# Rotary sine products split between GpSimd and VectorE, and a new order of small steps in a six-layer local-attention kernel

**Trace summary.** How to read it: one execution, slowest core, us unless ns; L and a number is a source line. 1 busy time by engine, 2 the same in 40 slices (tenths; PEclk the granted TensorE clock), 3 DMA queues, 4 the chain that set the end, 5 groups by cost and what they waited for, 6 DMA issues and landing times.

```text
span 2429.3 us, 95689 instructions
## 1 busy us (share of the span) xinstructions
PE 1936.4 (80%) x44564; PEld 1141.7 (47%) x44592; DVE 1208.2 (50%) x1390; ACT 1025.7 (42%) x1377; POOL 1461.8 (60%) x825
## 2 busy tenths in 40 slices
PE   1899885688788888887887897779878878888875
PEld 0444443444454554545544454445444545454542
DVE  2444544354655455554545564545465546555532
ACT  0434542434444444453444444434444444444431
POOL 3222215666787667694657875767767578658430
PEclk9957987899899889998999999999999999988986
DMA  4000002435343443534353535344434444343431
GB/s 118 1 1 2 2 1 62 93 75 116 82 106 79 96 111 77 112 82 103 70 115 77 113 73 115 91 95 95 99 86 104 90 91 107 86 96 81 90 76 32
DMA packets 105759, 194.45 MB, mean 80 GB/s; under 512 B 18580, under 2 KB 43538, under 8 KB 98194
## 3 DMA queue, kind: packets, MB, share of 16 engines
q1 hardware_dynamic: 105362, 188.32, 34.4%
HBM read 177.55 MB, written 4.46 MB: 75 GB/s over the span
## 4 chain that ended last, share of the span: by engine, by line
PE 52%; DVE 13%; issue 11%; POOL 11%; DMA 6%; ACT 5%; SPq 1%; ACTq 0%; POOLq 0%; DVEq 0%
PE bank L990 7%; PE ring L973 5%; PE bank L895 5%; DVE swapped L1479 5%; DMA r_all<-r_rows 4%; PE bank L872 3%; POOL swapped L589 3%; PE ring L687 3%; PE bank L1021 3%; DVE rot L1482 3%; POOL o_feat L599 3%; PE bank L791 2%; POOL rot L592 2%; PE ring L689 2%; PE ring L688 2%
## 5 line engine op out<-in xcount | busy, mean ns | idle before, releaser
L589 POOL TENSOR_TENSOR swapped<-swapped,tab_sb 128x1024 f32<-128x1024 f32 x192 | 462.6, 2409 | 526.9 <-DVE rot L1482 518.8
L592 POOL TENSOR_TENSOR rot<-rot,swapped 128x1024 f32<-128x1024 f32 x192 | 476.1, 2480 | 15.1
L1489 DVE SCALAR_TENSOR_TENSOR rot<-r_all,rot 128x2048 f32<-128x2048 f32 x96 | 232.0, 2417 | 389.0 <-DMA r_all<-r_rows 388.2
L1205 ACT ACTIVATE sq<-swapped 128x1024 f32<-128x1024 f32 x192 | 203.0, 1058 | 522.0 <-DVE swapped L1479 344.5
L895 PE MATMUL bank<-wv_sb,x_tok 128*32 128x128 f32 x6144 | 237.8, 295 | 114.9 <-ACT x_tok L1213 62.3
L895 PEld LDWEIGHTS bank<-wv_sb,x_tok 128*32 128x32 f32 x6144 | 175.5, 118 | 197.5 <-issue 103.9
L1479 DVE STREAM_SHUFFLE swapped<-ring 128x1024 f32<-128x1024 f32 x192 | 253.5, 1320 | 0.4
L599 POOL TENSOR_TENSOR o_feat<-o_feat,inv_all 128x1024 f32<-128x1024 f32 x96 | 226.5, 2381 | 40.2 <-DMA inv_all<-inv_rows 40.2
L973 PE MATMUL ring<-probs,v_sb 32*64 32x64 f32 (+1 forms) x12288 | 169.7, 238 | 78.5 <-issue 78.1
L1482 DVE TENSOR_TENSOR rot<-ring,tab_sb 128x1024 f32<-128x1024 f32 x192 | 231.5, 1206 | 0.0
L687 PE MATMUL ring<-xs_parts,w_hi 128*128 128x512 f32 x384 | 189.7, 494 | 29.5 <-DVE rot L1482 18.8
(11 more groups left out here) (149 smaller groups left out, 2964.9 us busy)
## 6 DMA issues: line engine op xcount, KB each, us to landing
r_all<-r_rows SPq DMA_DIRECT2D x192, 512.0 KB, 6.7
inv_all<-inv_rows SPq DMA_DIRECT2D x96, 512.0 KB, 6.3
tab_sb<-in_rotary SPq DMA_DIRECT2D x6, 1024.0 KB, 7.7
w_raw<-in_L_ffn_Wqkv SPq DMA_DIRECT2D x48, 128.0 KB, 6.4
wv_sb<-in_L_ffn_Wqkv SPq DMA_DIRECT2D x12, 256.0 KB, 7.9
wo_sb<-in_L_ffn_Wo SPq DMA_DIRECT2D x6, 512.0 KB, 8.9
x_tok<-state SPq DMA_DIRECT2D x24, 128.0 KB, 6.3
x_tok<-state SPq DMA_DIRECT2D x24, 127.8 KB, 6.6
```

What stands on the lines that cost most here:

```text
L589: pool.tensor_tensor(part, part, sin, ALU.mult).then_inc(s_sin, 1)
L592: pool.tensor_tensor(dst, dst, part, ALU.add).then_inc(s_rot, 1)
L1489: dve.scalar_tensor_tensor(out=dst, in0=r_all[:, c, :, :], scalar=NORM_CAP, in1=dst, op0=ALU.min, op1=ALU.mult).then_inc(s_fin, 1)
```

**Starting point.**

| | before |
| --- | --- |
| median of 3 runs (lowest, highest) | 2435.15 us (2424.35, 2445.74) |
| profiled execution: time, span | 2431.11 us, 2429.3 us |
| granted TensorE clock, mean | 0.904 |
| TensorE matmul busy | 1936.4 us (80%) |
| TensorE weight load busy | 1141.7 us (47%) |
| GpSimd busy | 1461.8 us (60%) |
| VectorE busy | 1208.2 us (50%) |
| ScalarE busy | 1025.7 us (42%) |

**Task.**

```python
for i in range(6):
    x = attn_layer(shift_tokens(x), Wqkv[i], q_scale[i], k_scale[i], Wo[i]) + x
    x = ffn_layer(shift_tokens(x), ...) + x

def attn_layer(x, Wqkv, qs, ksc, Wo):
    q, k, v = split heads of x @ Wqkv            # 16 heads of 64
    q = l2norm(q) * qs
    k = l2norm(k) * ksc
    q = q * cos * scale + rotate_half(q) * sin * scale
    k = k * cos * inv + rotate_half(k) * sin * inv
    sim = einsum(q, keys of own and previous window) * 8, masked
    out = softmax(sim) @ v                        # per window
    return out @ Wo

def ffn_layer(x, g, bln, W1, b1, W2, b2):
    xn = (x - mean) / sqrt(var + 1e-5) * g + bln
    a, gate = split(xn @ W1 + b1)
    return a * gelu(gate) @ W2 + b2
```

**Change tried.**

`add` on GpSimd multiplies by the sines for pairs 0 and 1 only; a new VectorE function `sines` does it for pairs 2 and 3, called after the fourth `rope` of a half, and has a semaphore of its own. `scale_out` moves from behind pair 0 to behind pair 1. On TensorE the steps `var`, `value_tile` 2 and 3, `norm2` 1 and `sum_probs` change places, and on ScalarE `max_rows`, both `exps`, `squares` 2, `rnorm` and `value_out` 2 and 3. The operations, their shapes and their number stay the same.

```diff
--- before.py
+++ after.py
@@ -294,7 +294,8 @@
         s_p = sem("qk_projected")
         s_sq = sem("qk_squared")
         s_sw = sem("halves_swapped")
-        s_sin = sem("swapped_times_sin")
+        s_sin = sem("first_swapped_times_sin")
+        s_sin2 = sem("last_swapped_times_sin")
         s_cos = sem("qk_times_cos")
         s_rot = sem("qk_rotated")
         s_n2 = sem("norm2")
@@ -580,14 +581,19 @@
                 one.then_inc(s_w, 1)
 
             def add(m, par, i):
-                l = m // (PAIRS * SEQS)
-                sin = tab_sb[:, (l % 2) * 4 * TOK + 2 * TOK:(l % 2) * 4 * TOK + 4 * TOK].rearrange("p (i t) -> p i t", i=2)
                 part, dst = swapped[m % 2][:], rot[:, par, i, :, :]
-                if m % (PAIRS * SEQS) == 0:
-                    pool.wait_ge(s_tab, l + 1)
-                pool.wait_ge(s_sq, m + 1)
-                pool.tensor_tensor(part, part, sin, ALU.mult).then_inc(s_sin, 1)
-                pool.wait_ge(s_sin, m + 1)
+                done = 2 * (m // GROUP) + i % 2 + 1
+                if i < 2:
+                    l = m // (PAIRS * SEQS)
+                    at = (l % 2) * 4 * TOK + 2 * TOK
+                    if m % (PAIRS * SEQS) == 0:
+                        pool.wait_ge(s_tab, l + 1)
+                    pool.wait_ge(s_sq, m + 1)
+                    pool.tensor_tensor(part, part, tab_sb[:, at:at + 2 * TOK].rearrange("p (i t) -> p i t", i=2), ALU.mult
+                                       ).then_inc(s_sin, 1)
+                    pool.wait_ge(s_sin, done)
+                else:
+                    pool.wait_ge(s_sin2, done)
                 pool.wait_ge(s_cos, m + 1)
                 pool.tensor_tensor(dst, dst, part, ALU.add).then_inc(s_rot, 1)
 
@@ -638,7 +644,7 @@
                         if s == SEQS - 1 and not last:
                             pool.wait_ge(s_p, PAIRS * g + 4 * a + i + 1)
                             split_pair(l + 1, 4 * a + i)
-                        if i == 0 and not (first and s == 0 and a == 0):
+                        if i == 1 and not (first and s == 0 and a == 0):
                             scale_out(n - 1, g, 1 - a)
                         if s == 1 and a == 1 and i == 0:
                             split_w1(l, 1 - par)
@@ -964,6 +970,7 @@
             def attend_local(n, a, e):
                 if e == 0:
                     pe.wait_ge(s_ve, 4 * (n + 1))
+                    pe.wait_ge(s_e, 2 * n + 2)
                 for j in range(e, BLOCKS, 2):
                     at, wide_ = WINDOW * j, queries(j, e)
                     for pair in range(GROUP):
@@ -1049,29 +1056,29 @@
                     max_scores(n, a, 1)
                     if not end:
                         value_tile(gn, an, parn, 1)
-                    step("", "var")
                     if not end:
                         project(gn, an, parn, 2)
                     turn_max(n, end)
-                    step("v1", "")
+                    step("v1", "var")
                     turned_scores(n, a, 0)
                     step("v2", "")
                     if not end:
                         norm2(n + 1, 0)
                         project(gn, an, parn, 3)
+                    turned_scores(n, a, 1)
+                    if not end:
                         value_tile(gn, an, parn, 2)
-                    turned_scores(n, a, 1)
+                    step("down", "g0")
                     if not end:
                         norm2(n + 1, 1)
-                    step("down", "g0")
-                    if not end:
-                        value_tile(gn, an, parn, 3)
                     if a == 0:
                         mine.get("wo0", nothing)()
                     else:
                         mine.get("g1", nothing)()
+                    if not end:
+                        value_tile(gn, an, parn, 3)
+                    attend_local(n, a, 0)
                     sum_probs(n, end)
-                    attend_local(n, a, 0)
                     if a == 0:
                         mine.get("wo1", nothing)()
                     else:
@@ -1302,22 +1309,22 @@
                     if not end:
                         squares(n + 1, 1)
                         value_out(n + 1, 1 - a, 1)
+                    max_rows(n)
                     step("", "rstd")
-                    max_rows(n)
-                    if not end:
+                    exps(n, 0)
+                    if not end:
+                        rnorm(2 * n + 2)
                         squares(n + 1, 2)
-                    exps(n, 0)
-                    if not end:
-                        rnorm(2 * n + 2)
                         squares(n + 1, 3)
+                    exps(n, 1)
+                    if not end:
                         value_out(n + 1, 1 - a, 2)
-                    exps(n, 1)
+                    step("", "g0")
                     if not end:
                         rnorm(2 * n + 3)
-                    step("", "g0")
+                    step("", "g1")
                     if not end:
                         value_out(n + 1, 1 - a, 3)
-                    step("", "g1")
                     invert_sums(n)
                     step("", "g2")
 
@@ -1482,6 +1489,13 @@
                 dve.tensor_tensor(rot[:, a, i, :, :].rearrange("p a t -> p (a t)"), both,
                                   tab_sb[:, at:at + 2 * TOK], ALU.mult).then_inc(s_cos, 1)
 
+            def sines(g, a, i):
+                m = 8 * g + 4 * a + i
+                at = ((g // SEQS) % 2) * 4 * TOK
+                part = swapped[m % 2][:].rearrange("p a t -> p (a t)")
+                dve.wait_ge(s_sq, m + 1)
+                dve.tensor_tensor(part, part, tab_sb[:, at + 2 * TOK:at + 4 * TOK], ALU.mult).then_inc(s_sin2, 1)
+
             def final(n, a, c):
                 dve.wait_ge(s_rb[c], 32 * (n + 1))
                 dve.wait_ge(s_rot, 4 * n + 2 * c + 2)
@@ -1573,6 +1587,8 @@
                     step("p2", "")
                     if not end:
                         rope(gn, an, 3)
+                        sines(gn, an, 2)
+                        sines(gn, an, 3)
                     step("residual", "")
                     if not end:
                         final(n + 1, 1 - a, 0)
@@ -1586,6 +1602,8 @@
             dve.memset(x_shift[HALF:P, :, 0:1], 0.0).then_inc(f_x, 1)
             for i in range(4):
                 rope(0, 0, i)
+            sines(0, 0, 2)
+            sines(0, 0, 3)
             final(0, 0, 0)
             body(0, new=False, old=False)
             body(1, old=False)
```

More of the change, by code:

```diff
@@ L1061, in body @@
                         project(gn, an, parn, 3)
-                        value_tile(gn, an, parn, 2)
                     turned_scores(n, a, 1)
                     if not end:
-                        norm2(n + 1, 1)
+                        value_tile(gn, an, parn, 2)
                     step("down", "g0")
                     if not end:
-                        value_tile(gn, an, parn, 3)
+                        norm2(n + 1, 1)
                     if a == 0:
@@ L1304, in body @@
                         value_out(n + 1, 1 - a, 1)
+                    max_rows(n)
                     step("", "rstd")
-                    max_rows(n)
-                    if not end:
-                        squares(n + 1, 2)
                     exps(n, 0)
@@ L1311, in body @@
                         rnorm(2 * n + 2)
+                        squares(n + 1, 2)
                         squares(n + 1, 3)
-                        value_out(n + 1, 1 - a, 2)
                     exps(n, 1)
                     if not end:
-                        rnorm(2 * n + 3)
+                        value_out(n + 1, 1 - a, 2)
                     step("", "g0")
                     if not end:
+                        rnorm(2 * n + 3)
+                    step("", "g1")
+                    if not end:
                         value_out(n + 1, 1 - a, 3)
-                    step("", "g1")
                     invert_sums(n)
```

**Forecast.** The prediction took a loop through GpSimd's pair 1 add, the fourth shuffle and the norms' DMA to hold up TensorE, the fullest engine. Sum: 2435 - 60 - 5 + 5 = 2375 us, range 2325 to 2425 us.

**Effect.** New time over old: 0.9706, so faster.

The changed kernel takes 2371.35 us (median of 4 runs, 2352.53 to 2394.58) against 2432.72 us (median of 4), 61 us less. The forecast was 2375 us. Runs of one kernel differ by about 1% either way here, so each comparison is also given as a ratio with a 95% interval: here 0.9706 (0.9645 to 0.9767). The ratios leave out runs in which the chip was in a slower state, here the one of 2394.58 us at a granted clock of 0.885, and so differ a little from those of the medians (here 0.975).

A forecast was written before the change was run, and what follows sets the result against it.

The forecast's parts named there:

- the GpSimd and VectorE part alone: Shuffle waits on VectorE for GpSimd's add of pair 1: at most 107.8 us removable, 60 us counted as gain.
- A second term: ScalarE exponentials freed from a square waiting for TensorE, and norm sums given other TensorE work ahead: 5 us gain.
- The step that failed: TensorE's queue nearly matches the loop in half bodies with output projection, so a little over half of 107.8 us counts.
- the prediction's own chain: Second-half loop: pair 1's add, fourth shuffle, square, norm sum, rnorm, store and spread (4.66 and 7.43 us), last `final`.
- its place holds the fourth shuffle: On GpSimd, head scalings moved behind pair 1 let pair 1 be added up to 4.8 us sooner, freeing `swapped`.
- Nearly free: Two VectorE sine products of about 1.2 us run after the last shuffle, before a `final` waiting for DMA.
- The slowing of VectorE and GpSimd by one another: VectorE and GpSimd overlap more and slow one another: about 5 us added to the time.
- strongest rival: Norm sum behind feed-forward matmuls and value copy costs 72 us, half of 60 us lost; slower by over 1%: 0.07.

**Why the time was right and the reason mostly wrong.**

**The size.** The forecast took 60 us off 2435 us; 61 us came (2371.35 against 2432.72 us). The sum ascribed 60 us of it to the GpSimd and VectorE part alone, and that term is wrong: alone that part gave nothing. A second term, 5 us for the new order on TensorE and ScalarE, was far too small: that part alone gave 41 us. That the two errors nearly cancelled, and the time came out within 4 us, was luck.

**The step that failed: of the 107.8 us in which the fourth shuffle waited for GpSimd's add of pair 1, a little over half, 60 us, would come off the time.** With only the GpSimd and VectorE part done, these waits vanished and the kernel took 2429.04 against 2428.83 us. A wait on a chain that feeds the end is worth something only if nothing else on the way is later. By the timelines two things were. The second norm sum also waits for TensorE's own list, which stood 1.3 us per half (62.3 us in all) in front of a value tile, for the first rnorm, the ScalarE step that turns norm sums into factors. And the second norms' small store took 4.2 us on average in second halves (the halves with heads 8 to 15) of the kernel before, against 1.8 us on a free queue, as it was mostly issued while the 1 MB spread of the first norms or weight loads were under way: putting the shuffle 0.8 us earlier moved that store from 29.5 to 29.0 us after the start of the half, but the spread behind it went from 33.7 to 34.1 us, with the first norms. The 4.66 us store in the prediction's own chain was already such a delayed one. No run took either of the two away together with the shuffle waits and nothing else.

**The main cause: the first rnorm ends about 2 us earlier, and with that in place the head scaling behind pair 1 counts too.** On ScalarE square 2 stood ahead of the first exponential and rnorm, and itself waited for the norm sum; measured from that norm sum's start, rnorm ended after 4.6 us, and after 2.6 us with the square behind it. With that square alone moved behind rnorm the kernel took 2387.16 against 2430.8 us, ratio 0.983 (0.971 to 0.994). The norms then go out by DMA sooner: in second halves the first `final` started after 28.1 us instead of 31.3 us. Second halves fell from 41.4 to 38.9 us, while first halves grew from 41.0 to 41.4 us. With that and the head scaling behind pair 1, two moves of the whole change, it took 2367.72 against 2440.66 us, ratio 0.973; the whole change gives 0.971 with an interval of 0.965 to 0.977. The prediction had seen the first move ("exponentials no longer stand behind a square that waits for TensorE") but gave it, together with the norm sums, 5 us, and named no way from it to the norms' DMA. The move alone measured 43.6 us, almost nine times that.

**The head scaling.** It was right that its place holds the fourth shuffle: with the scaling put back behind pair 0 in the changed kernel, 104.1 us of waits for GpSimd came back and the kernel took 2390.82 us, ratio 0.985 instead of 0.971. But that worth, about 20 us, showed only with the early rnorm in place.

**The sine products on VectorE.** "Nearly free" is right, and they are also worth nothing: with all four back on GpSimd the kernel took 2360.46 us, ratio 0.970. With these products on GpSimd the adds of a half had ended 5.4 us in the mean before the last `final` started, which waits for DMA; once in the whole run a `final` waited for an add. The slowing of VectorE and GpSimd by one another was forecast as 5 us of time; it shows in single instructions (below), not in the total.

**TensorE's own order.** The whole new order of TensorE and ScalarE, with GpSimd and VectorE as before, took 2388.06 us, ratio 0.981, no more than the square alone. It divides its gain otherwise: first halves 39.3 us instead of 41.0, second halves 41.2 instead of 41.4. In second halves the second norm sum started 2.8 us after the fourth shuffle had ended, against 1.9 us before: it waits for the copy of a value tile, and this copy now stands behind the second exponential. Single moves on TensorE gave nothing: with the value tile behind the scores the kernel took 2443.03 against 2430.8 us, as the wait in front of the norm sum grew from 78.8 to 138.1 us; with the norm sum behind the feed-forward matmuls 2448.56 against 2440.66 us, as value tiles then waited 97.6 us for rnorm.

**The way to the slower side.** The prediction's strongest rival, 2477 us, had the second norm sum late, behind the feed-forward matmuls and behind a value copy that follows the exponentials, at 1.5 us in each of 48 halves. This is real but smaller: with the new order alone the second norms are stored 1.3 us later in second halves (30.8 against 29.5 us) and 1.0 us later in first halves. The copy is what delays it in second halves; with only the feed-forward matmuls put ahead of it the norm sum started 2.0 us after the fourth shuffle had ended, against 1.9 us before. The early rnorm and the head scaling more than paid it back, and no run of the whole change was slower than one before.

What stays open: whether another way for the small store would free the end of second halves, and what the weight and table loads cost that share the queue with the norms in about half of the second halves (42.9 us long before, the others 40.0 us). With only the 128 KB input loads moved behind the second norms in the queue the kernel took 2442.86 against 2440.66 us, so those loads are not the cause. The 7.6 to 8.2 us from the second norms' spread to the end of a second half are the transfer itself: the first norms' spread takes 7.8 to 8.6 us to the instruction that reads it.

**What to carry to other kernels.**

When two chains meet in front of an instruction, the wait that the profile names can be worth nothing: here 107.8 us of one wait and 62.3 us of another, each taken away by itself, gave nothing. Follow both inputs, and look for a third chain, here a DMA queue, that ends just behind them. Look also at whatever stands in an engine's list ahead of the instruction that starts a DMA round trip: one 1.06 us square that itself waited held the first norms back by 1.5 us in first and 3.0 us in second halves, in the means. And split a change before crediting the part that gave it its name.

**What the runs showed of the hardware.**

A small DMA issued behind a large one can inherit its landing time. The 16 KB store took 1.8 us to the next issue on a free queue; in first halves of the kernel before, issued 3.0 to 4.5 us after a spread of 1 MB, it took 4.6 us on average (4.0 us where nothing else was in the queue), and the next issue came within 1.2 us of the first instruction that reads the spread.

GpSimd and VectorE slowed each other where both read two operands from SBUF. An add of 4.41 us, from the run with only the square and the head scaling moved, started 0.1 us after a `final` on VectorE and ended 2.2 us after it had ended, as if it had first waited for it:

```profile
2017.75 2.29 DVE L1488 SCALAR_TENSOR_TENSOR rot<-r_all,rot 128x2048 f32<-128x2048 f32 x1 [1.17 <-DMA r_all<-r_rows]
2017.85 4.41 POOL L592 TENSOR_TENSOR rot<-rot,swapped 128x1024 f32<-128x1024 f32 x1
```

Such adds are in the kernel before too (longest 4419 ns, shortest 2337 ns). What the change adds is how often they meet: GpSimd's adds took 2480 ns on average before and 2767 ns after, and VectorE's sine products 1376 ns on average, 1205 ns at the shortest and 3416 ns at the longest (shortest, median and longest in the row):

```profile
L1497 DVE TENSOR_TENSOR swapped<-swapped,tab_sb x96: 1205/1215/3416, 388.4 to 2243.4; 128x1024 f32<-128x1024 f32 x96
```

The excess of the longest, 2.1 us for the add and 2.2 us for the product, is about one whole instruction of the other engine (2.3 us for `final`, 2.4 us for a GpSimd product, add or scaling). The Trainium skill, "SBUF — State Buffer", section "Terms", says that the port pair of the two engines is "exclusive, held for the full instruction", and that the loser is blocked. These rows agree. The product that stays cheap beside GpSimd, the cosine product at 1207 ns, reads one operand from PSUM.
